# GpSimd's f32 additions for the mean, placed up to two slots sooner in phase one

## The diff under test

The offsets at which the seven steps of a tile's sum are listed, counted from the slot of the tile's last unit, change in phase one. The steps are, in order: pair 0, pair 1, part 1, pair 2, part 2, pair 3, total. The steps of phase two keep their places.

```diff
     for i in range(7):
-        SUM_AT.setdefault(UIDX[(t, NB - 1)] + (-2, -1, 0, 1, 2, 2, 3)[i], []).append((t, i))
+        SUM_AT.setdefault(UIDX[(t, NB - 1)] + (-2, -1, -1, 0, 0, 1, 1)[i], []).append((t, i))
         if t < LAST:
             SUM_AT.setdefault(NU + 8 * t + (8, 8, 8, 8, 9, 9, 9)[i], []).append((T + t, i))
```

## What the kernel has to compute

```python
g, v, d = x @ Wg + bg, x @ Wv + bv, x @ Wd + bd
x_scan = sigmoid(g) * tanh(v)
a = 0.001 + 0.998 * sigmoid(d)
h = scan(h_prev * a + x_scan)          # along the 4096 positions
x = layernorm(x + h)                   # over the 1024 features

xr = mu_r * x + (1 - mu_r) * x_prev    # x_prev: x one position earlier
xk = mu_k * x + (1 - mu_k) * x_prev
x = layernorm(x + sigmoid(xr @ W_r.T) * (square(relu(xk @ W_k.T)) @ W_v.T))
```

## The kernel as it stood

| | before |
|---|---|
| time, median of 3 runs | 775.57 us (775.55 to 775.65) |
| the profiled execution's time | 775.6 us |
| span of its slowest core (core 2) | 774.0 us |
| spans of the 8 cores | 765.1 to 774.0 us |
| mean granted TensorE clock, by core | 0.961 to 0.967 |
| TensorE matmul busy | 705.2 us (91%) |
| VectorE busy | 501.3 us (65%) |
| GpSimd busy | 452.0 us (58%) |
| ScalarE busy | 441.5 us (57%) |

### Profiler output for the unedited kernel

One profiled execution on the slowest core, in us unless ns is written; L12 is line 12 of the kernel. 1 busy time (PEld: TensorE's weight loads), 2 busy tenths in 40 slices (PEclk: granted clock), 3 DMA queues, 4 the chain that ended last, 5 costly groups with the idle time before them and its releaser, 6 DMA issues.

```text
span 774.0 us, 11809 instructions; the slowest of 8 cores (765.1 to 774.0 us)
## 1 busy us (share of the span) xinstructions
PE 705.2 (91%) x3226; PEld 320.2 (41%) x3226; DVE 501.3 (65%) x493; ACT 441.5 (57%) x664; POOL 452.0 (58%) x425
## 2 busy tenths in 40 slices
PE   8868889799797997969969999999999999999994
PEld 3323334344343442424424444444444444444463
DVE  2331647567486674776877795848587776949467
ACT  0422454364544644446537877869495959596653
POOL 3654857768599686875876626181817163453632
PEclk9988999899999998998989999999999999999997
DMA  8994355637668486853710507070604233150223
GB/s 166 150 162 70 66 96 150 104 64 186 117 128 178 70 191 108 229 134 60 191 41 31 202 1 219 0 218 2 195 24 137 82 107 113 55 164 8 103 109 110
DMA packets 39952, 87.85 MB, mean 113 GB/s; under 512 B 3536, under 2 KB 5584, under 8 KB 38096
## 3 DMA queue, kind: packets, MB, share of 16 engines
q1 hardware_dynamic: 31152, 67.17, 30.0%
q0 software_dynamic: 8736, 19.93, 16.9%
HBM read 73.45 MB, written 33.55 MB: 138 GB/s over the span
## 4 chain that ended last, share of the span: by engine, by line
PE 72%; DMA 8%; POOL 7%; issue 6%; DVE 4%; ACT 2%; DVEq 0%; SPq 0%; POOLq 0%; ACTq 0%
PE b L805 40%; PE b L781 28%; DMA y1d<-z 3%; DMA wgb<-wg 3%; POOL zs L341 2%; DMA y1a<-xt 2%; DVE z L585 1%; POOL var L349 1%; POOL aa L309 1%; PE b L838 1%; DMA wdb<-wd 1%; DVE z L601 1%; PE psm L813 1%; ACT sg L424 1%; PE psq L815 1%
## 5 line engine op out<-in xcount | busy, mean ns | idle before, releaser
L585 DVE TENSOR_TENSOR_SCAN z<-aa,carry,sg 128x512 f32<-128x512 f32 x64 | 87.1, 1361 | 91.6 <-POOL carry L316 65.4
L323 POOL TENSOR_TENSOR z<-z,xres 128x512 f32<-128x512 f32 x56 | 115.5, 2063 | 11.8 <-POOL carry L316 11.8
L781 PE MATMUL b<-xbf,wgb 128*128 128x512 bf16 x376 | 97.5, 406 | 8.4 <-DMA wgb<-wg 8.4
L309 POOL TENSOR_SCALAR aa<-aa 128x512 f32<-128x512 f32 x64 | 43.5, 679 | 93.8 <-ACT aa L430 91.1
L805 PE MATMUL b<-kab,wob 128*128 128x512 bf16 x448 | 97.8, 379 | 0.0
L781 PE MATMUL b<-xbf,wvb 128*128 128x512 bf16 x376 | 91.4, 387 | 3.8 <-DMA wvb<-wv 3.8
L781 PE MATMUL b<-xbf,wdb 128*128 128x512 bf16 x376 | 89.9, 382 | 0.7 <-DMA wdb<-wd 0.7
L362 POOL TENSOR_TENSOR r<-r,y1a 128x512 f32<-128x512 f32 x32 | 37.1, 1182 | 86.1 <-DVE r L650 86.1
L573 DVE TENSOR_TENSOR sg<-sg,b 128x512 f32<-128x512 f32 x64 | 43.5, 679 | 57.3 <-ACT b L427 57.3
L463 ACT ACTIVATE rl<-b 128x512 f32<-128x512 f32 x64 | 37.9, 594 | 74.3 <-PE b L805 70.0
L424 ACT ACTIVATE sg<-b,bpk_s 128x512 f32<-128x512 f32 x64 | 44.0, 687 | 54.8 <-PE b L781 54.6
(11 more groups left out here) (107 smaller groups left out, 1264.4 us busy)
## 6 DMA issues: line engine op xcount, KB each, us to landing
y1d<-z SPq DMA_DIRECT2D x16, 1024.0 KB, 6.3
xres<-xt SPq DMA_DIRECT2D x56, 256.0 KB, 5.6
yt<-r SPq DMA_DIRECT2D x14, 1024.0 KB, 5.3
z<-y1d SPq DMA_DIRECT2D x32, 256.5 KB, 5.9
y1a<-y1d SPq DMA_DIRECT2D x24, 256.5 KB, 6.3
xbf<-xt POOLq DMA_DIRECT2D x10, 512.0 KB, 9.9
y1a<-xt SPq DMA_DIRECT2D x8, 256.0 KB, 10.9
wgb<-wg POOLq DMA_DIRECT2D x8, 256.0 KB, 12.7
```

Source lines behind the costliest of these rows:

```text
L309: g.tensor_scalar(out=ring(aa, u, 2), in0=ring(aa, u, 2), scalar1=0.998, scalar2=0.001, op0=ALU.mult, op1=ALU.add).then_inc(s_aff, 1)
L323: g.tensor_tensor(out=zb, in0=zb, in1=residual, op=ALU.add).then_inc(s_z, 1)
L585: v.tensor_tensor_scan(out=zcols(t, k, k + 1), data0=ring(aa, u, 2), data1=ring(sg, u, 2), initial=carry[:, k:k + 1], op0=ALU.mult, op1=AL ...
L781: mm = p.matmul(out=bank[b + gi][:, :], lhsT=wt(w, k, kc), rhs=blk(xin[t % 3], kc), start=(kc == 0), stop=(kc == NB - 1))
```

## Expected

The prediction took TensorE's seven phase-one waits for GpSimd's last addition, 39.4 us, as the bound; 13 us from the sum-of-squares limit, raised to 18 us for longer waits and the clock, gave 757 us, range 738 to 773 us.

## Timing with the edit

Run time went down by 4.3%.

| | before | changed |
|---|---|---|
| time, median of 4 runs | 775.61 us (775.55 to 775.73) | 742.75 us (741.07 to 823.87) |
| ratio to before, 95% interval | | 0.9569 (0.9545 to 0.9593) |
| profiled execution's time, span of its slowest core | 775.6, 774.0 us | 743.88, 742.2 us |
| spans of the 8 cores | 765.1 to 774.0 us | 732.7 to 742.2 us |
| mean granted TensorE clock, by core | 0.961 to 0.967 | 0.980 to 0.989 |

The change made the kernel 33 us faster (775.61 - 742.75).

What follows compares the result with a forecast made beforehand.

Steps and rivals of the forecast that it cites:

- the likeliest case: Whole kernel: 757 us, a gain put at 18 us; chance 0.80 for faster by over 0.2%.
- the wait would move to the sum of squares: Phase one statistics: TensorE would wait for VectorE's sum of squares, ending near 245.1, going on at 245.2 instead of 247.07.
- 1.9 us a tile, 13 us in seven: Phase one statistics: TensorE goes on 1.9 us sooner in the tile shown, taken for seven tiles as 13 us.
- the 5 us added for longer waits and the clock together: Phase one: more gain in tiles with longer waits, and a higher TensorE clock behind shorter waits, bringing the whole to 18 us.
- The way to the other side: Phase one: last residual addition and ScalarE square late, affine step slips 7.5 us, seven tiles lose 0.6 us each, 780 us; slower 0.11.

## Afterwards

### Why the prediction was right, and where its sum was off

The direction and the mechanism were right, and the time, 742.75 us, lies in the range of 738 to 773 us; the likeliest case, 757 us, was 14 us too slow: 33 us were gained where 18 were forecast.

- **The main cause.** TensorE stopped once per tile for GpSimd's last addition for the mean, the total, 39.4 us in seven tiles of phase one. This addition stood in GpSimd's order behind another unit's affine step and residual addition and, in five of the seven tiles, behind the issue of loads of a later tile. With that one addition alone put one slot sooner, and the other six left in place, the kernel ran at 0.9551 of before (0.9475 to 0.9627), not to be told from the whole change (0.9569, 0.9545 to 0.9593), and the seven waits fell to 15.9 us. With only two of the partial additions (part 1 and pair 2) moved one slot ahead, and the last three steps (part 2, pair 3 and the total) left in place, it ran at 1.0181 (1.0150 to 1.0211), so the gain is not in an earlier start of the partial sums.
- **That the wait would move to the sum of squares**, which the second matmul of the statistics needs, was right, and so was its mechanism. The forecast was that three additions ahead of the affine step of the next tile's second unit delay that step by 5.04 us, so that VectorE's sum of squares ends 2.8 us after TensorE has come to the statistics. In the tile from which the forecast was read the total ended 3.7 us before TensorE came (between 1.3 and 4.3 us by the forecast), the step moved from 8.3 to 2.9 us ahead of TensorE's coming, 5.4 us, and the sum of squares ended 2.7 us behind it. The wait fell from 4.74 us for the total to 2.49 us for the sum of squares, 2.25 us where 1.9 were forecast.
- **The term that was off most is "1.9 us a tile, 13 us in seven".** The tile it was read from was the one with the shortest wait before and the second longest after. Over the seven the waits fell from 39.4 to 13.2 us, 3.7 us a tile, 26.2 us in all. One tile's slack was multiplied by seven, and the 5 us added for longer waits and the clock together did not make up for it.
- **The second is the clock.** It had no term of its own, only a share of those 5 us. Measured by itself, with 20 useless matmuls in each of the seven waits and the additions left where they were, keeping it up was worth 10.8 us (ratio 0.9861, 0.9836 to 0.9885), although it still fell behind two of the seven. In the trace of before the clock was granted at 0.50 to 0.65 in the 4 us behind each of the seven waits; after the change it was granted at 1.00 behind five and at 0.67 and 0.59 behind the two longest, and TensorE's busy time fell from 705.2 to 694.0 us with the same matmuls.
- **The way to the other side** that the prediction named, the last block's residual addition and its square on ScalarE coming late, is real: with only part 1 and pair 2 moved, GpSimd idled 2.38 us in the tile looked at for ScalarE's evictions behind that square, and the seven waits rose from 39.4 to 49.1 us. In the whole change this delay does not reach TensorE through the total, which there ends 3.7 us before TensorE comes. With part 2, pair 3 and the total moved alone the kernel took 739.34 us (0.9531, 0.9517 to 0.9545), so moving part 1 and pair 2 at best brings nothing.
- **What holds the sum of squares now** is settled only in part. With the total put behind the affine step, the step stood 4.2 instead of 2.9 us ahead of TensorE's coming but had waited 0.91 us for ScalarE, and the kernel took 746.43 us. GpSimd's order and ScalarE's both hold it; how much each costs stays open.

### What to carry to other kernels

An in-order engine's last small result can hold TensorE although the engine is busy only 58% of the span: look at what stands ahead of it in the engine's order, and move that one instruction, not its whole family. Before the sum is made, look for the next input that TensorE needs at the same place and by how much it is ahead (here the sum of squares, by 2.2 us), and read the wait in every tile, not in one. A stop of TensorE costs its length and the slow matmuls behind it; here the second part, measured by filling the stops with useless matmuls, was 10.8 us beside 39.4 us of waits.

### What the hardware showed unexpectedly

The length of one GpSimd addition depends on what VectorE does beside it: in tile 3 the total took 1.26 us before and 1.94 us after the change, the same 128x512 operation, and its two part sums 1.28 to 2.24 us. After the change the long ones stand beside VectorE instructions that read two f32 tensors from SBUF, and a VectorE instruction too is longer where GpSimd was first. From the changed kernel's timeline, 204 to 226 us:

```profile
204.13 1.26 POOL L323 TENSOR_TENSOR z<-z,xres 128x512 f32<-128x512 f32 x1 [0.21 <-POOL carry L316]
...
204.34 2.14 DVE L585 TENSOR_TENSOR_SCAN z<-aa,carry,sg 128x512 f32<-128x512 f32 x1 [1.86 <-POOL carry L316]
...
220.67 1.25 DVE L610 TENSOR_TENSOR zq<-zq 128x1024 f32<-128x1024 f32 x1 [2.37 <-ACT zq L442]
...
221.11 1.94 POOL L349 TENSOR_TENSOR var<-zs 128x512 bf16<-128x512 f32 x1 [0.27 <-POOL zs L334]
...
224.78 1.28 DVE L585 TENSOR_TENSOR_SCAN z<-aa,carry,sg 128x512 f32<-128x512 f32 x1 [2.25 <-POOL carry L316]
...
224.92 2.20 POOL L323 TENSOR_TENSOR z<-z,xres 128x512 f32<-128x512 f32 x1 [0.21 <-POOL carry L316]
```

The residual addition that started first (204.13) took 1.26 us and the scan beside it 2.14 instead of 1.28; the one that started 0.14 us behind its scan (224.78, 1.28 us) took 2.20 us and ended 1.06 us behind the scan's end. The Trainium skill, page "SBUF — State Buffer", section "Who interferes with whom", says that a VectorE instruction with two SBUF inputs contends with a GpSimd instruction that reads SBUF, over a shared pair of ports that is an exclusive lock, and that the order of issue decides which of them is blocked; these rows agree, with the one that started later being the longer one both times. Little of the gain can come from it: GpSimd's busy time fell by 5.4 us (452.0 to 446.6) and VectorE's by 3.6 us (501.3 to 497.7) over the whole span, while TensorE's waits changed by 26.2 us.
